# A decoder layer on one core: transposes of a constant ahead of the first products, the first pair's products by part, the cross context's high parts released sooner, the last tile stored in halves

## The diff under test

Twelve transposes of the tile `ones` into bank 7 stand ahead of TensorE's first products, and wait only for the constants. The first pair (g = 0, c = 0) no longer waits for all parts of a block before it starts it: it takes, in each block, the products of the parts in the order w_hi x_hi, w_lo x_hi, w_hi x_lo, each with a wait of its own, for both halves. ScalarE's first five high parts of the cross context wait for a new signal from the middle of the last fold (after the inner blocks 0 to 3 of its second half) in place of its end; VectorE, which writes the low parts, has the wait for the end. The last tile is normalised in two halves of 512 columns by VectorE, (y - mean) * rstd, without the GpSimd step that made -mean * rstd, and each half is stored by a transfer of its own of 256 KB.

```diff
--- before.py
+++ after.py
@@ -45,6 +45,7 @@
 CHUNK = 2 * P
 BANK = 512
 SLOTS = 4
+WARM_TURNS = 12
 V_SLOTS = 6
 T_SLOTS = 7
 ALONE = 12
@@ -410,6 +411,7 @@
 
 
 
+        wq_half_used = b_spread
         X1PS, ACC, SPS = (bank[2], bank[3]), (bank[4], bank[5]), (bank[6], bank[7])
 
         def key_use(it):
@@ -782,6 +784,12 @@
 
             for q in range(TWOS):
                 for n in (2 * q, 2 * q + 1):
+                    if n == TILES - 1:
+                        for half in range(2):
+                            cols = slice(half * BANK, (half + 1) * BANK)
+                            sp.wait_ge(y3_part, PARTS * TWOS + half + 1)
+                            sp.dma_start(ot[n * P:(n + 1) * P, cols], x2_slot(n)[:, cols]).then_inc(out_stored[n % 2], 16)
+                        continue
                     sp.wait_ge(y3_ready, n + 1)
                     sp.dma_start(ot[n * P:(n + 1) * P, :], x2_slot(n)[:, :]).then_inc(out_stored[n % 2], 16)
                 for n in (2 * q, 2 * q + 1):
@@ -789,7 +797,7 @@
                         sp.wait_ge(out_stored[n % 2], 16 * (q + 1))
                         load_x2(n + RING)
             for j in range(2):
-                sp.wait_ge(out_stored[j], 16 * TWOS)
+                sp.wait_ge(out_stored[j], 16 * (TWOS + j))
 
 
         @block.tensor
@@ -815,15 +823,29 @@
                 wait(pe, f_copied, 2 * b)
                 turn(decode_tiles(b)[1][:, :].bitcast(F32), banks, fps_ready)
 
+            def first_pair():
+
+                for kt in range(KT):
+                    for ready, wt, xt in ((w_hi_ready, w_hi, x_hi), (w_lo_ready, w_lo, x_hi), (x_lo_ready, w_hi, x_lo)):
+                        pe.wait_ge(ready, kt + 1)
+                        if ready is w_hi_ready:
+                            pe.wait_ge(x_hi_ready, kt + 1)
+                        for half in range(2):
+                            mm = nc.tensor.matmul(PAIR_BANK[0][half][:, :], wt[:, 0, kt, half * P:(half + 1) * P], xt[:, kt, :],
+                                                  start=kt == 0 and ready is w_hi_ready, stop=kt == KT - 1 and ready is x_lo_ready)
+                            if kt == KT - 1 and ready is x_lo_ready:
+                                mm.then_inc((a_done, b_done)[half], 1)
+
             def qk_pair(g, c, turned=None):
 
                 n = PAIRS * g + c
                 wait(pe, r_ready, n - 1)
+                if n == 0:
+                    first_pair()
+                    return
                 for kt in range(KT):
                     if turned is not None and kt == TURN_KT:
                         turn_f(turned)
-                    if g == 0 and c == 0:
-                        pe.wait_ge(w_lo_ready, kt + 1)
                     if g == 0 and c == 1 and kt % 4 == 0:
                         pe.wait_ge(w_lo_ready, KT + kt // 4 + 1)
                     if g == 0 and c > 1 and kt % 4 == 0:
@@ -852,6 +874,10 @@
                                                       stop=not low and kt == KT - 1 and w is w_lo and t % 2 == 1,
                                                       skip_group_check=True)
                         mm.then_inc(x_lo_used if low else x_used, 1)
+
+            pe.wait_ge(consts_step, 2)
+            for _ in range(WARM_TURNS):
+                nc.tensor.transpose(bank[7][:, 0:P], ones[:, :], ident[:, :])
 
             for i, at in enumerate(ORDER):
                 if at[1] < PAIRS:
@@ -1066,6 +1092,8 @@
                         mm = product(bank[2 * slot + half][:, :], wk_hi[:, slot, dt, :], wk_lo[:, slot, dt, :],
                                      wq_hi[:, dt, half * BANK:(half + 1) * BANK],
                                      wq_lo[:, dt, half * BANK:(half + 1) * BANK], dt == 0, dt == KT - 1)
+                        if m == KT - 1 and half == 1 and dt == KT // 2 - 1:
+                            mm.then_inc(wq_half_used, 1)
                     mm.then_inc(m_done, 1)
 
             def u_row(m, slot):
@@ -1481,7 +1509,7 @@
                     act.wait_ge(cT_ld, 16 * KT * (g + 1))
                 copy(cT_hi[:, kt, :], src[:, kt, :]).then_inc(cT_hi_ready, 1)
 
-            act.wait_ge(m_done, 2 * KT)
+            act.wait_ge(wq_half_used, 5)
             for kt in range(5):
                 ctx_high(0, kt, cT_first)
             act.wait_ge(fps_ready, 2 * BATCH)
@@ -1650,8 +1678,7 @@
                 part_high(q, A22)
                 if q > 1:
                     normalise3(2 * q - 1)
-            for n in (TILES - 2, TILES - 1):
-                normalise3(n)
+            normalise3(TILES - 2)
 
 
         @block.vector
@@ -2095,6 +2122,7 @@
             dve.sem_inc(x1ps_free, 2)
             dve.sem_inc(cu_free, 1)
             dve.sem_inc(acc_free, 2)
+            dve.wait_ge(m_done, 2 * KT)
             for kt in range(5):
                 ctx_low(0, kt, cT_first)
             m_low(KT - 1, 1, 0)
@@ -2194,6 +2222,10 @@
                 if q:
                     half_stats(q, C21_OUT, 1, 0)
                     row_stats(q, 1)
+            dve.wait_ge(y3_rstd, 2 * TILES - 1)
+            for half in range(2):
+                y = x2_slot(TILES - 1)[:, half * BANK:(half + 1) * BANK]
+                nc.vector.tensor_scalar(y, y, mv3[:, 1, 0:1], rv3[:, 1, 1:2], ALU.subtract, ALU.mult).then_inc(y3_part, 1)
 
 
         @block.gpsimd
```

## What the kernel has to compute

```python
def reference(x, ctx, w_qkv, w_o, Wq, bq, Wk, bk, qweight, lut4, lut8, bias):
    x = _layernorm(x + attn(x, w_qkv, w_o))          # softmax(rope(q) rope(k)^T / sqrt(32)), causal, @ v @ w_o
    x = _layernorm(x + xattn(x, ctx, Wq, bq, Wk, bk)) # softmax((x Wq^T + bq)(ctx Wk^T + bk)^T / 32) @ ctx
    x = _layernorm(x + ffn(x, qweight, lut4, lut8, bias))  # x @ dequant(...)^T + bias
    return x                                          # the row norms of x stay under 64: the 4-bit weights are used
```

## Baseline

| | |
|---|---|
| time, median of 3 (us) | 1242.52 (1241.6 to 1245.41) |
| the profiled execution's own time / its span (us) | 1240.88 / 1239.0 |
| PE / VectorE / ScalarE / GpSimd busy | 98% / 69% / 47% / 50% |
| PE's part of the chain that ended last | 91% |
| granted clock, 5.6 to 11.2 us and 11.2 to 17.0 us | 1.00 and 1.00 |
| matmuls in those two stretches | 12 and 27 |
| starts of the matmuls of a block of six, from 9.13 us | 9.13, 9.56, 9.99, 10.41, 10.84 |
| the same, from 11.95 us | 11.95, 12.18, 12.41, 12.64, 12.87 |
| VectorE, a tensor-scalar operation on 128x1024 (L1747) | 0.81 us |
| issues of the last two stores | 1233.22 to 1236.27 us |

### Profiler output for the unedited kernel

One profiled execution on the slowest core, in us unless ns is written; L12 is line 12 of the kernel. 1 busy time (PEld: TensorE's weight loads), 2 busy tenths in 40 slices (PEclk: granted clock), 3 DMA queues, 4 the chain that ended last, 5 costly groups with the idle time before them and its releaser, 6 DMA issues.

```text
span 1239.0 us, 23600 instructions
## 1 busy us (share of the span) xinstructions
PE 1219.4 (98%) x8134; PEld 1037.4 (84%) x8134; DVE 859.5 (69%) x2483; ACT 579.6 (47%) x1659; POOL 617.6 (50%) x522
## 2 busy tenths in 40 slices
PE   8999999999999999999999999999999999999997
PEld 6888889999778888888887887888888888888886
DVE  7999989666878888788776973354362634866564
ACT  5131212547877877878860222342342424743332
POOL 3522122357866776776750000454556354985552
PEclk9999999999999999999999999999999999999999
DMA  8254535455775535535533113327243365623211
GB/s 291 71 192 135 172 122 181 145 175 153 199 209 150 142 112 156 144 105 159 146 108 122 51 39 110 145 68 265 67 162 118 120 221 182 224 79 145 98 73 68
DMA packets 130870, 174.12 MB, mean 141 GB/s; under 512 B 36672, under 2 KB 91968, under 8 KB 130112
## 3 DMA queue, kind: packets, MB, share of 16 engines
q1 hardware_dynamic: 130752, 172.62, 44.0%
HBM read 115.94 MB, written 56.62 MB: 139 GB/s over the span
## 4 chain that ended last, share of the span: by engine, by line
PE 91%; DMA 3%; POOL 2%; ACT 1%; DVE 1%; SPq 1%; issue 1%; POOLq 0%; DVEq 0%; ACTq 0%
PE bank L799 14%; PE bank L801 14%; PE bank L800 14%; PE bank L993 12%; PE bank L927 6%; PE bank L885 5%; PE bank L912 4%; PE bank L1241 4%; PE bank L1239 4%; PE bank L1240 4%; PE bank L850 3%; PE bank L958 2%; PE bank L808 2%; DMA vv<-v_scr 1%; PE bank L962 1%; PE bank L881 1%
## 5 line engine op out<-in xcount | busy, mean ns | idle before, releaser
L2249 POOL TENSOR_TENSOR prob<-prob,rinv 128x512 f32<-128x512 f32 x192 | 206.4, 1077 | 136.8 <-DVE rinv L1806 136.3
L1361 ACT ACTIVATE prob<-bank,nmax 128x256 f32<-128x256 f32 (+1 forms) x512 | 211.7, 430 | 68.3 <-DVE nmax L1798 68.2
L1798 DVE CUSTOM_DVE_ANT_0 bank<-bank,mask 128x256 f32<-128x256 f32 (+1 forms) x512 | 170.4, 385 | 30.2 <-issue 21.1
L927 PE MATMUL bank<-ident,prob 128*128 128x128 f32 x768 | 115.2, 273 | 2.7 <-POOL prob L2249 2.7
L927 PEld LDWEIGHTS bank<-ident,prob 128*128 128x128 f32 x768 | 93.9, 140 | 27.2 <-POOL prob L2249 5.4
L1361 ACT ACTIVATION_READ_ACCUMULATOR prob<-bank,nmax 128x1 f32 x512 | 109.9, 215 | 0.0
L1962 DVE SCALAR_TENSOR_TENSOR k_lo<-bank,bA,k_hi 128x512 fp32r<-128x512 f32 x32 | 24.0, 751 | 122.5 <-ACT k_hi L1497 121.1
L912 PE MATMUL bank<-k,q 96*128 96x256 f32 (+1 forms) x512 | 103.4, 304 | 1.8 <-DMA vv<-v_scr 1.8
L993 PE MATMUL bank<-wo_hi,att_hi 128*128 128x512 f32 x256 | 103.7, 405 | 0.3 <-DVE y L1844 0.2
L993 PE MATMUL bank<-wo_hi,att_lo 128*128 128x512 f32 x256 | 101.4, 396 | 0.0
L799 PE MATMUL bank<-cT_hi,m_hi 128*128 128x512 f32 x256 | 100.4, 392 | 0.7 <-DVE cT_lo L1661 0.7
(11 more groups left out here) (223 smaller groups left out, 3297.0 us busy)
## 6 DMA issues: line engine op xcount, KB each, us to landing
q<-qk_scr SPq DMA_DIRECT2D x192, 128.0 KB, 2.9
x_st<-x_scr SPq DMA_DIRECT2D x32, 512.0 KB, 4.1
qk_scr<-rot SPq DMA_DIRECT2D x60, 256.0 KB, 2.6
xc_in<-x_cols SPq DMA_DIRECT2D x32, 256.0 KB, 4.9
y<-x SPq DMA_DIRECT2D x16, 512.0 KB, 5.0
x_scr<-y SPq DMA_DIRECT2D x16, 512.0 KB, 3.0
cx_in<-ctx_in SPq DMA_DIRECT2D x16, 512.0 KB, 4.8
x_scr<-x_st SPq DMA_DIRECT2D x16, 512.0 KB, 3.2
```

The lines of the kernel that those rows point to most:

```text
L927: mm = nc.tensor.transpose(tb[:, at * P:(at + 1) * P], prob[:, k % 4, c:c + P], ident[:, :])
L1361: mm = nc.scalar.activation(prob[:, k % 4, i * keys:(i + 1) * keys], SBANK[pos][:, i * keys:(i + 1) * keys], ACT.Exp, bias=nmax[:, k % 4, ...
L1798: mm = nc.vector.tensor_tensor_reduce(part, part, mask[:, 2 * P - keys:2 * P], 1.0, BIGGEST, ALU.add, ALU.min, nmax[:, k % 4, i:i + 1])
L2249: nc.gpsimd.tensor_tensor(pr, pr, rinv[:, k % 4, 0:n].unsqueeze(2).to_broadcast([P, n, keys]), ALU.mult)\
```

## A guess before measuring

TensorE, busy for 98% of the span, was taken to bound the kernel. Gains of 1.75 (start), 0.6 (cross context) and 0.85 (end) sum to 3.2 us, giving 1239.3 us, range 1236.8 to 1242.0.

## Measured

Run time stayed within half a per cent, down by 0.16%.

| | before | after |
|---|---|---|
| time, median of 22 runs each (us) | 1241.6 (1238.75 to 1245.41) | 1239.66 (1237.28 to 1242.54) |
| the profiled execution: its own time / its span (us) | 1240.88 / 1239.0 | 1239.72 / 1236.6 |
| TensorE busy | 98% | 99% |

The ratio is 0.9984 with a 95% interval of 0.9976 to 0.9991: 1.9 us faster by the medians (1.1 to 3.0 us by the interval), where 3.2 were forecast. The span of the one profiled execution fell by 2.4 us.

A forecast was written before the change was run, and what follows sets the result against it.

The forecast's parts named there:

- 1.75 us from the start: First pair of blocks: earlier, faster products gain 2.1 us, less 0.35 waiting for the next pair's low part.
- the sum: Whole kernel: gains at start, cross context and end, 1.75 + 0.6 + 0.85 = 3.2 us, 0.26%.
- the path between is TensorE's own work, so the three add up: Between start, cross context and end, only TensorE's work counts, so all three gains reach the total: 3.2 us.
- full speed at about 7.5 us: First block: after 5.4 us of nearly gapless TensorE work, product spacing falls to 0.23 us.
- The price named for a clock that rises no sooner: Start: by-part order alone then gives about 0.8 us, and the time is 1240.3 us.
- The forecast's 0.6 us: Cross context: high parts come before the fold ends, removing 0.6 of TensorE's 0.7 us wait.
- Forecast 0.85 us: Last tile: last issue about 1235.45 instead of 1235.95, half-size store perhaps 0.35 us sooner; 0.85 us gained.
- The rival that the earlier start makes it slower: Attention stage: shifted loads and decoding open waits of some 5 us, giving 1247 us; chance of slower 0.04.

## Looking back

### Why the forecast had the right sign and was too large

**What the change brings, and through what.** It made the kernel 1.9 us faster (1.1 to 3.0), of 3.2 forecast. The surest part is the end of the kernel: from the start of TensorE's last product to the end of the span it took 7.7 us in all eight profiles without this part and 6.7 to 6.8 in all three with the last tile in halves. The part forecast as the largest, 1.75 us from the start, does not last: with the start alone put into the kernel before, all work stood within 0.01 us of before at 300 us, in two profiles. The time was 0.9992 (0.9981 to 1.0003) and 0.9996 (0.9983 to 1.0009) of it, which by itself tells 1.75 us neither from nothing nor from the whole.

**Where luck came in.** The profile after is 2.4 us shorter than the one before. It stands 0.2 us ahead at 300 us, wins 1.4 more by 400 us, wins 0.6 in the cross context and loses 0.7 again, and wins 1.0 at the end. The 1.4 us are no term of the sum, and their cause is open (below); without them that profile would have gained about 1 us. The forecast of the time, 1239.3 us against 1239.66 measured, was also near because it was counted from a median of three runs, 1242.52 us, where 22 runs gave 1241.6.

**The step that failed: "the path between is TensorE's own work, so the three add up".** It rested on TensorE being busy for 98%. A wait that is not there does not say how close it is. VectorE is busy for 49.1 of the 50 us from 24 to 74 us, before and after, splitting and decoding in a fixed order, and the low part of x that the second group of tokens needs comes at the end of it: its subtraction started at 73.39 us before and took 0.69, and TensorE wanted it at 74.47, only 0.4 us later. A TensorE that comes 1.9 us sooner finds it missing: the profile after has a new wait of 1.21 us for it at 74.06 us. With the masked copies of the decoding cut from 1024 to 64 columns, VectorE was busy for 44.85 of those 50 us, the wait was gone, and the start's lead of 1.3 us was carried to 300 us as 1.2 us. The times of these two lightened kernels were 1240.76 without the start and 1239.32 with it; how much of that is the lead is not shown, as the start alone also came out 0.5 to 1.2 us under before by the times. A second profile of the unchanged kernel before says the same: there TensorE was 0.5 us sooner at the second pair, waited 0.36 us at the same place, and started at the same 74.47 us. That VectorE does not come sooner is the main cause of the missing gain.

**Why VectorE did not come forward with TensorE.** VectorE was done with the first pair's rotation 0.6 us sooner (the first bit operation starts at 22.16 instead of 22.76 us), and lost 0.4 of that at once. GpSimd was splitting weights, and the operations that spread bits waited for it. VectorE and GpSimd in the profile after, timeline:

```profile
22.87 2.43 POOL L2251 TENSOR_TENSOR w_lo<-w_in,w_hi 128x1024 fp32r<-128x1024 f32 x1
...
22.93 2.54 DVE L1746 TENSOR_SCALAR bits<-planes 128x128 int32<-128x128 int32 x1
```

An operation whose median is 0.30 us took 2.54, and ended at 25.47, as GpSimd's own of 22.87 ended at 25.30. The next two took 2.51 and 2.50 us in the same way. Before, the pair stood at 23.09 and 23.14. GpSimd's start hangs on the loads of the third pair's weights, which the change does not touch (0.2 us apart in the two profiles). The Trainium skill, page SBUF — State Buffer, section Who interferes with whom, says that a VectorE operation in a two-port mode and a GpSimd operation take a shared pair of ports exclusively, and that the later one blocks until the other ends. The trace agrees: the later one started 0.06 us behind GpSimd's and ended 0.17 us behind it. Which mode the operation was in is shown by no row.

**The clock at the start: near, and worth less than it looked.** The forecast had full speed at about 7.5 us; the spacing of the products halved at 6.9. Its rise scatters from profile to profile: the four with the transposes have it at 5.5 to 7.0 us, the six in which each block waited for all its parts at 10.3 to 12.0, and the one by part without the transposes at 9.1. So the 7.5 us, taken over from the work ahead of the rise in one profile, was a forecast within that scatter. The third block started at 8.77 us (forecast 9.15, before 11.25) and the next pair waited 0.45 us for its low part (forecast 0.35). All of that was near, and ended at 74 us. The price named for a clock that rises no sooner, 0.8 us left from the order by part alone, did not come out either: without the transposes the work stood 0.04 us ahead at 300 us. The two spacings of 0.43 and 0.23 us are the array's 1.2 and 2.4 GHz, while the granted clock in the rows reads 1.00 for both stretches. The Trainium skill, page TensorE: Matmul & The Clock Gate, section What's actually happening, says that the array starts at 1.2 GHz and that its own activity releases 2.4; the trace agrees by the spacing, not by the granted clock.

**The cross context: won as forecast, then mostly lost.** The wait of 0.66 us for the first low part is gone in all three profiles with this part, and VectorE stands 0.63 to 0.68 us earlier at 800 us. But at about 1118 us TensorE comes to tiles whose loads have just landed or have not, and these three profiles lose 0.7 to 0.9 us there, where the eight without the part lose 0 to 0.5. In the profile after, a wait of 0.20 us for such a load is seen. The loads were issued at the same place relative to the work, within 0.1 us, so no run shows why they should land later; with three profiles it may be scatter. The forecast's 0.6 us is therefore not shown to reach the end.

**The end: right, a little low.** Forecast 0.85 us, measured 1.0. Each half took 0.54 us (forecast 0.45). From the end of the last statistics to the last issue it was 2.63 us (1233.64 to 1236.27) and is 2.05 (1232.24 to 1234.29), and from there to the end of the span 2.7 and 2.3.

**The rival that the earlier start makes it slower.** It named new waits of some 5 us in the attention stage. None of that size came: the new wait is the one of 1.21 us at 74 us, and it only took the lead back.

**What stays open.** The profile after won 1.4 us between 300 and 400 us, and none of the five profiles with the new start shows a wait for the second stage's values (`vv`) between 342 and 350 us, while the five with the old start have 0.8 to 1.8 us of waits for them up to 360 us. The lead is not needed for it: with the new order of products but the old waits, so that the second pair began at 19.40 us as before, that wait was absent too, and the time was 0.9995 (0.9984 to 1.0007) of before. The DMA engines carry their full load there (a share of 1.0 to 1.1), and landings scatter: two profiles of the same kernel before lie 1.0 us apart over that stretch. Whether the altered program changes how these loads land was not settled. By the times, the kernel with the start alone was 0.8 and 1.2 us under before by the medians of two sets, and neither interval tells that from none.

Open too is a fall of the clock in mid-kernel. In three of the eleven profiles (the lightened kernel with the start, the one by part without transposes, and one of the two with the context and the last tile alone) seven or eight products in a row, between 724 and 771 us, stood 0.43 us apart at a granted clock of about 0.6, and all later work moved back by 1.6 us. The second profile of the last of these kernels has none, so it need not come with the program; why it comes is not shown. One such fall is as large as most of what is told apart here.

### What to carry to other kernels

An engine without waits has no measured slack: before counting a lead, follow the next product that needs another engine, and read how long ahead of it that engine was done. Here 0.4 us at 74 us bounded a lead of 1.9 us. Time taken off behind TensorE's last product, as at the end here, needs no such reading. Where parts of a change are worth 1 us in 1240, the times of 12 runs can't tell them apart, and the same instruction's place in two profiles can, as long as the stretches with crowded loads are read from more than one profile, and the spacing of the products is searched for a stretch at half speed.

### What the runs showed of the hardware that was not expected

- The granted clock reads 1.00 from 5.6 to 11.2 us, in which the products' spacing was still 0.43 us, against 0.23 later. There the spacing is the surer sign.
- In three of eleven profiles products stood 0.43 us apart for 3 us or a little more between 724 and 771 us, while TensorE was busy for 4.00 of 4 us; there the granted clock did show it (0.57 from 764 to 768 us, against 1.00 in a profile without it). Each cost 1.6 us.
- With twelve fp32 transposes ahead of the first products the spacing halved at 5.5 to 7.0 us in four profiles, without them at 9.1 us in the one with the same order of products.
- A bit operation of VectorE of 0.30 us took 2.54 us beside a GpSimd subtraction of 2.43 us, and ended 0.17 us after it.
- Two profiles of one program, the kernel with the start alone, agree within 0.04 us from 300 to 500 us, through a stretch in which two profiles of the kernel before lie 1.0 us apart.
